# Rounding the feed-forward weights to float8 with clamp, int8 and copy on GpSimd, with means and roundings alternating

## The edit

The rounding had four arithmetic steps over two engines. `p1` on GpSimd took two instructions (multiply by the scale and add 1.5 * 2^23; clamp between that number -1 and +1), and `p2` took the number off again and wrote float8: on VectorE in the slots of attention, on ScalarE after it. Now GpSimd does all in three instructions: clamp the weight between plus and minus the mean, multiply by the scale into an int8 tile, and copy that to float8. VectorE writes the negative mean for it once for each weight. `p2` is gone, a piece's staging tile counts as free in the plan from `p1` on, and `p1` and the store may take slots in which a group is being finished ("quiet" no longer holds them). The background order was mean 0, mean 1, mod, rounding 0, rounding 1, mean 2, rounding 2; it is mean 0, mod, then mean 1 and rounding 0 piece by piece in turn, mean 2 and rounding 1 in turn, and rounding 2.

```diff
--- before.py
+++ after.py
@@ -7,6 +7,7 @@
 F32 = mybir.dt.float32
 BF16 = mybir.dt.bfloat16
 I32 = mybir.dt.int32
+I8 = mybir.dt.int8
 FP8 = mybir.dt.float8e4
 AF = mybir.ActivationFunctionType
 ALU = mybir.AluOpType
@@ -47,7 +48,6 @@
         self.uses = [0] * 4
         self.piece = {}
         self.stg_uses = [0] * 4
-        self.p1i = {}
         self.make()
 
     def bank(self, b):
@@ -78,7 +78,7 @@
         ended = len(order)
         queue, st = deque(), {"cur": None, "at": 0, "due": 0.0, "ended": ended, "one": False,
                               "now": 0}
-        scaled, meaned = set(), set()
+        scaled, placed = set(), set()
 
         def put(kind, a, b, c, first=False):
             n, cost = size[kind]
@@ -110,16 +110,13 @@
                     if J.kind == "sc":
                         scaled.add(J.a)
 
-        bg = deque()
-        for m in range(2):
-            bg.extend(("mean", m, k) for k in range(32))
+        bg = deque(("mean", 0, k) for k in range(32))
         bg.append(("sum", 0, 0))
         bg.extend(("mod", 0, k) for k in range(24, 48))
-        bg.append(("sum", 1, 0))
         for m in range(2):
-            bg.extend(("tern", m, k) for k in range(32))
-        bg.extend(("mean", 2, k) for k in range(32))
-        bg.append(("sum", 2, 0))
+            for k in range(32):
+                bg.extend((("mean", m + 1, k), ("tern", m, k)))
+            bg.append(("sum", m + 1, 0))
         bg.extend(("tern", 2, k) for k in range(32))
         later = deque()
         rest, rest_end = deque(), [-9]
@@ -134,10 +131,10 @@
             if kind == "p1":
                 if m not in scaled:
                     return False
-                self.p1i[(m, k)] = len(self.p1i)
-            if kind == "p2" and (m, k) not in self.p1i:
+            if kind == "store" and ("p1", m, k) not in placed:
                 return False
-            if kind in ("mean", "p2"):
+            placed.add((kind, m, k))
+            if kind in ("mean", "p1"):
                 held[self.piece[("mean" if kind == "mean" else "tern", m, k)][0]] = False
             self.parts[slot].append((kind, m, k))
             return True
@@ -146,7 +143,7 @@
             quiet = not rest and step > rest_end[0] + 1
             for _ in range(len(later)):
                 when, what, last = later.popleft()
-                if when <= step and quiet and part(slot, *what):
+                if when <= step and (quiet or what[0] in ("p1", "store")) and part(slot, *what):
                     bgs["under"] -= last
                 else:
                     later.append((when, what, last))
@@ -165,10 +162,11 @@
                     self.piece[(kind, m, k)] = (b, self.stg_uses[b])
                 if kind != "sum":
                     self.loads[slot].append((kind, m, k))
-                ps = {"mean": ["mean"], "tern": ["p1", "p2"], "mod": ["mod"],
+                ps = {"mean": ["mean"], "tern": ["p1", "store"][:1 + (m == 2)], "mod": ["mod"],
                       "sum": ["sum", "scale"] if m != 1 else ["sum", "vb", "scale"]}[kind]
                 for i, p in enumerate(ps):
-                    later.append((step + bgs["ahead"] + 3 * i, (p, m, k), i == len(ps) - 1))
+                    later.append((step + bgs["ahead"] + i, (p, m, k),
+                                  i == (0 if kind == "tern" else len(ps) - 1)))
 
         def queue_group(c, q):
             todo = [(c, 0, q + 1)] if q < 3 else []
@@ -388,6 +386,7 @@
     bnm = at("bnm", 2.09375, [128, 8], F32)
     rstd = at("rstd", 2.6875, [128, 48], F32)
     macc = at("macc", 206, [128, 96], F32)
+    tint = at("tint", 206.5, [128, 1024], I8)
     mstat = at("mstat", 2.34375, [128, 12], F32)
     nkm = at("nkm", 2.40625, [128, 16], F32)
     m1 = at("m1", 2.5625, [128, 16], F32)
@@ -515,8 +514,7 @@
         sem("v_vq"), sem("v_ot"))
 
     own_g = sem("own_g")
-    fills, x_normp, q_done, p1_done, xo_done = (
-        sem("fills"), sem("x_normp"), sem("q_done"), sem("p1_done"), sem("xo_done"))
+    fills, x_normp, q_done, xo_done = sem("fills"), sem("x_normp"), sem("q_done"), sem("xo_done")
 
     cent, aff, siz = sem("cent"), sem("aff"), sem("siz")
     stg_free = [sem("stg_free%d" % i) for i in range(4)]
@@ -874,15 +872,6 @@
                 norm2(g, stage)
             for g, stage in plan.qn[slot]:
                 quant(g, stage)
-            for kind, m, k in plan.parts[slot]:
-                if kind == "p2" and (slot[0] != "s" or slot[1] >= LAST):
-                    b, use = plan.piece[("tern", m, k)]
-                    if m == 2 and k >= 2:
-                        act.wait_ge(d_td[k % 2], 16 * (k // 2))
-                    act.wait_ge(p1_done, plan.p1i[(m, k)] + 1)
-                    dst = tdo[k % 2] if m == 2 else (tg, tu)[m][:, k * 1024:(k + 1) * 1024]
-                    se.activation(dst, stg[b], AF.Identity, bias=cst[:, 2:3],
-                                  saturate=False).then_inc(stg_free[b], 1)
 
         def gate_up(g):
             def size_of(i):
@@ -1053,6 +1042,8 @@
                 ve.tensor_scalar(ms[:, 0:1], bank[:, 0:1], 1.0 / (NI * D), 1e-5, ALU.mult,
                                  ALU.max).then_inc(out[J.bank], 1)
                 dve.wait_ge(out[J.bank], J.use)
+                then(ve.tensor_scalar(ms[:, 3:4], ms[:, 0:1], -1.0, None, ALU.mult))
+                wait_own()
                 ve.reciprocal(ms[:, 1:2], ms[:, 0:1]).then_inc(scale_done, 1)
 
         def taken_out(slot):
@@ -1234,15 +1225,6 @@
                 elif kind == "vb":
                     dve.wait_ge(mod_done, 40)
                     ve.tensor_scalar(bvec, modv[:, 32:40], 1.0, None, ALU.add).then_inc(vb_done, 1)
-                elif kind == "p2" and slot[0] == "s" and slot[1] < LAST:
-                    b, use = plan.piece[("tern", m, k)]
-                    if m == 2 and k >= 2:
-                        dve.wait_ge(d_td[k % 2], 16 * (k // 2))
-                    dve.wait_ge(p1_done, plan.p1i[(m, k)] + 1)
-                    dve.wait_ge(pe_turn, 32)
-                    dst = tdo[k % 2] if m == 2 else (tg, tu)[m][:, k * 1024:(k + 1) * 1024]
-                    ve.tensor_scalar(dst, stg[b], -RND, None, ALU.add,
-                                     saturate=False).then_inc(stg_free[b], 1)
 
         def between(slot):
             for g, stage in plan.ln[slot]:
@@ -1369,7 +1351,8 @@
 
     def gpsimd_program():
         pool, ge = View(nc.gpsimd), nc.gpsimd
-        rows = {"tern": 0, "own": 0, "q": 0}
+        freed = [None]
+        rows = {"own": 0, "q": 0}
 
         def load_wqk(c):
             if c >= 2:
@@ -1390,8 +1373,9 @@
                     qz = Qz[(4 * c + n) % 3]
                     pool.wait_ge(out[J.bank], J.use)
                     pool.wait_ge(km_done, c + 1)
-                    pool.wait_ge(p1_done, rows["tern"])
                     pool.wait_ge(q_done, rows["q"])
+                    if freed[0]:
+                        pool.wait_ge(stg_free[freed[0][0]], freed[0][1])
                     ge.tensor_scalar(qz[0][64:65, :], yrt[64:65, :], col[64:65, :], TOP,
                                      ALU.mult, ALU.add).then_inc(own_g, 1)
                     rows["own"] += 1
@@ -1418,13 +1402,25 @@
                     pool.wait_ge(d_stg[b], 16 * use)
                     pool.wait_ge(scale_done, m + 1)
                     pool.wait_ge(q_done, rows["q"])
-                    ge.tensor_scalar(stg[b], stg[b], mstat[:, 4 * m + 1:4 * m + 2], RND,
-                                     ALU.mult, ALU.add).then_inc(own_g, 1)
+                    ge.tensor_scalar(stg[b], stg[b], mstat[:, 4 * m:4 * m + 1],
+                                     mstat[:, 4 * m + 3:4 * m + 4], ALU.min,
+                                     ALU.max).then_inc(own_g, 1)
                     rows["own"] += 1
                     pool.wait_ge(own_g, rows["own"])
-                    ge.tensor_scalar(stg[b], stg[b], RND + 1.0, RND - 1.0, ALU.min,
-                                     ALU.max).then_inc(p1_done, 1)
-                    rows["tern"] += 1
+                    if freed[0]:
+                        pool.wait_ge(stg_free[freed[0][0]], freed[0][1])
+                    ge.tensor_scalar(tint, stg[b], mstat[:, 4 * m + 1:4 * m + 2], 1.0, ALU.mult,
+                                     ALU.mult).then_inc(own_g, 1)
+                    rows["own"] += 1
+                    if m == 2 and k >= 2:
+                        pool.wait_ge(d_td[k % 2], 16 * (k // 2))
+                    pool.wait_ge(pe_turn, 32)
+                    if m == 1:
+                        pool.wait_ge(mod_done, 48)
+                    pool.wait_ge(own_g, rows["own"])
+                    dst = tdo[k % 2] if m == 2 else (tg, tu)[m][:, k * 1024:(k + 1) * 1024]
+                    ge.tensor_copy(dst, tint, saturate=False).then_inc(stg_free[b], 1)
+                    freed[0] = (b, use)
 
         def between(slot):
             for g, stage in plan.ln[slot]:
@@ -1530,7 +1526,7 @@
 
```

(2 more changed lines are left out.)

## What the kernel has to compute

```python
def _weight_quant(w):
    scale = 1.0 / jnp.clip(jnp.mean(jnp.abs(w)), 1e-05)
    wq = jnp.clip(jnp.round(w * scale), -1.0, 1.0) / scale
    return w + jax.lax.stop_gradient(wq - w)
def _act_quant(x):
    scale = 127.0 / jnp.clip(jnp.max(jnp.abs(x), axis=-1, keepdims=True), 1e-05)
    xq = jnp.clip(jnp.round(x * scale), -128.0, 127.0) / scale
    return x + jax.lax.stop_gradient(xq - x)
def _bitlinear(x, w):
    return jnp.einsum('bsi,oi->bso', _act_quant(x), _weight_quant(w))
...
# z [8, 2048, 1024], W_qkv [3072, 1024], gate and up [4096, 1024], down [1024, 4096], all float32
mod = (_silu(c) @ wmod).reshape(8, 6, 1, -1)
sa, ca, ga, sb, cb, gb = (mod[:, i] for i in range(6))   # ga, gb: kept at least 0.25 in size
h = _layernorm(z) * (1 + ca) + sa
x = z + ga * attention(h, W_qkv)
h = _layernorm(x) * (1 + cb) + sb
out = x + gb * _bitlinear(_silu(_bitlinear(h, w_gate)) * _bitlinear(h, w_up), w_down)
```

## The kernel as it stood

| | |
|---|---|
| median of 3 runs | 1570.13 us (1569.14 to 1571.71) |
| profiled execution | 1573.53 us; span of its slowest core 1571.8 us |
| PE busy | 1398.9 us (89% of the span) |
| DVE busy | 1111.8 us (71%) |
| ACT busy | 1022.5 us (65%) |
| POOL busy | 379.9 us (24%) |
| chain that ended last | PE 67%, DVE 13%, issue 6%, ACT 4%, DMA 4%, POOL 3% |

### One profiled run, no edit

The page is one execution under the profiler, slowest core; times in us unless marked ns, Lnnn a source line. Parts: engine busy times, 40 slices in busy tenths (PEclk is TensorE's granted clock), DMA queues, the critical chain, the costliest instruction groups (busy, mean ns, idle before and its releaser), DMA issues.

```text
span 1571.8 us, 29369 instructions; the slowest of 8 cores (1556.5 to 1571.8 us)
## 1 busy us (share of the span) xinstructions
PE 1398.9 (89%) x9702; PEld 955.1 (61%) x9702; DVE 1111.8 (71%) x1794; ACT 1022.5 (65%) x1322; POOL 379.9 (24%) x341
## 2 busy tenths in 40 slices
PE   0489899999999999999757996999999999999997
PEld 0354344434453354433346785888898888988886
DVE  5667787788766656678767776768686777777561
ACT  2348777787778877888925578756657474755451
POOL 7210000001256765541214452101010000101011
PEclk9689999999999999999979997999999999999998
DMA  8926655655254644456534544506042230405043
GB/s 275 294 65 198 201 162 183 212 208 204 97 165 155 174 161 148 148 163 221 186 111 128 169 144 149 168 2 188 2 121 69 65 125 27 163 2 162 2 146 110
DMA packets 88371, 222.82 MB, mean 142 GB/s; under 512 B 8480, under 2 KB 37408, under 8 KB 88224
## 3 DMA queue, kind: packets, MB, share of 16 engines
q1 hardware_dynamic: 86208, 214.60, 42.7%
q0 software_dynamic: 1728, 6.29, 2.3%
q10 hardware_dynamic: 288, 0.07, 0.0%
HBM read 206.24 MB, written 20.97 MB: 145 GB/s over the span
## 4 chain that ended last, share of the span: by engine, by line
PE 67%; DVE 13%; issue 6%; ACT 4%; DMA 4%; SPq 3%; POOL 3%; DVEq 0%; POOLq 0%; ACTq 0%
PE psS L710 13%; PE psS L719 13%; PE psV L740 12%; PE psV L636 10%; PE psS L620 9%; PE psP L583 3%; PE psP L599 3%; DVE Dt L1065 1%; DVE Dt L1071 1%; SPq L1496 1%; POOL stg L1421 1%; DMA stg<-wg 1%; SPq L1501 1%; DMA xin<-x 1%; ACT PT L929 1%
## 5 line engine op out<-in xcount | busy, mean ns | idle before, releaser
L929 ACT ACTIVATE PT<-psS 128x1024 bf16<-128x1024 f32 x512 | 508.1, 1027 | 145.5 <-PE psS L620 139.3
L620 PE MATMUL psS<-Qz,Kz 128*128 128x512 bf16 x1024 | 309.5, 385 | 28.6 <-ACT PT L929 21.3
L636 PE MATMUL psV<-PT,Vt 128*128 128x512 bf16 x1024 | 286.6, 382 | 16.4 <-DVE Rt L1075 16.2
L719 PE MATMUL psS<-hq,tu 128*128 128x256 bf16 x2048 | 249.0, 276 | 19.7 <-DVE gup L1268 19.7
L710 PE MATMUL psS<-hq,tg 128*128 128x256 bf16 x2048 | 248.5, 275 | 9.2 <-DVE hq L1169 9.2
L740 PE MATMUL psV<-gq,dt 128*128 128x256 bf16 x2048 | 235.2, 276 | 17.3 <-DMA dt<-td 12.4
L719 PEld LDWEIGHTS psS<-hq,tu 128*128 128x128 fp8e4 x2048 | 201.8, 99 | 46.7 <-issue 21.8
L740 PEld LDWEIGHTS psV<-gq,dt 128*128 128x128 fp8e4 x2048 | 202.5, 99 | 44.7 <-issue 19.4
L710 PEld LDWEIGHTS psS<-hq,tg 128*128 128x128 fp8e4 x2048 | 202.5, 99 | 35.2 <-issue 9.9
L620 PEld LDWEIGHTS psS<-Qz,Kz 128*128 128x128 bf16 x1024 | 92.3, 98 | 167.4 <-issue 96.8
L636 PEld LDWEIGHTS psV<-PT,Vt 128*128 128x128 bf16 x1024 | 99.4, 98 | 143.2 <-issue 28.8
(11 more groups left out here) (143 smaller groups left out, 1570.7 us busy)
## 6 DMA issues: line engine op xcount, KB each, us to landing
stg<-wg SPq DMA_DIRECT2D x64, 512.0 KB, 5.7
stg<-wu SPq DMA_DIRECT2D x64, 512.0 KB, 4.9
stg<-wd SPq DMA_DIRECT2D x64, 512.0 KB, 4.7
dt<-td SPq DMA_DIRECT2D x64, 512.0 KB, 4.6
wm<-wmodT SPq DMA_DIRECT2D x48, 512.0 KB, 9.2
xin<-x SPq DMA_DIRECT2D x16, 512.0 KB, 16.3
xr<-xT SPq DMA_DIRECT2D x32, 256.0 KB, 3.4
x2d<-xr SPq DMA_DIRECT2D x32, 256.0 KB, 2.0
```

Source lines behind the costliest of these rows:

```text
L620: ins = te.matmul(bankS(2 * b + hd), Kz[c % 2][hd][:, kt * 128:(kt + 1) * 128], Qz[g % 3][hd], start=True, stop=True)
L636: ins = te.matmul((psA, psD)[hd], Vt[c % 3][:, vo:vo + 128], PT[a % NPT][:, hd * 512:(hd + 1) * 512], start=(kt == 0), stop=(kt == 15))
L719: ins = te.matmul(bankS(2 + b)[:, o_ * 256:(o_ + 1) * 256], tu[:, w:w + 128], hq[g % 2][:, db * 256:(db + 1) * 256], start=(db == 0), stop ...
L929: se.activation(PT[s % NPT], psS[:, (s % 2) * 1024:(s % 2 + 1) * 1024], AF.Exp, scale=0.125).then_inc(act_exp, 1)
```

## Expected

TensorE was taken to bound the kernel, so the change could only give back its stalls: -6 (attention) - 12 (down-weight wait) - 4 (ScalarE) + 7 (GpSimd) = -15 us, for 1555 us, between 1540 and 1574.

## On the chip

Change in run time: +1.4%.

The changed kernel is slower: 1.0138 times the time of before, with a 95% interval of 1.011 to 1.0166, some 22 us. The profiled execution took 1596.03 us, its slowest core 1594.5 us.

What follows compares the result with a forecast made beforehand.

Steps and rivals of the forecast that it cites:

- The pieces run ahead into attention: Staging tiles free after one stage, so many down pieces are rounded inside attention, the last done well before 950 us.
- GpSimd's part, charged with 7 us: Three GpSimd instructions make a piece about 3.3 us instead of 2.2; queueing near the end of attention costs 7 us.
- The opposite case that was named: Pieces take 5 us or more, scores wait for shifted queries, last down piece ends later: about 1582 us; slower 0.17.
- Which work suffers: Near the end of attention, query shifts and the first layer norm queue behind pieces on GpSimd, within the 7 us charge.
- The wait of 12.4 us for the stored down weight goes: Behind attention, TensorE's 12.4 us wait for the first load of the stored down weight disappears, counted as -12 us.
- ScalarE's relief gives 4 us more: ScalarE loses 32 instructions of 1.13 us, which sat between its other work in the second gate/up group: -4 us.
- About 6 us in attention from taking the second rounding stage off VectorE: About a third of TensorE's stalls on VectorE in attention (16.2 and 5.7 us) comes back: -6 us.
- The share of 94%: In attention, TensorE is busy about 94% of the time.

## Review

### Why the prediction was wrong

The main cause of the slowdown: the new plan rounds 19 of the 32 down-weight pieces in the last steps of attention, one about every 2.8 us, on a GpSimd that needs 3.7 us for each. The second layer norm of the first token group queues behind them, and VectorE works on part of it at half its pace beside the busy GpSimd. These pieces cost 30.4 us of attention: with them held back until attention had ended and nothing else changed, attention took 687.5 us instead of 717.9 (697.7 in the kernel before). The whole kernel gained only some 12 us by that, since a wait for the down weight came back. With all 19 in place but one GpSimd instruction in each instead of three (the copy; clamp and scaling left out), the kernel ran at 0.9959 of the time before, instead of 1.0138.

Point by point, what was forecast and what came:

- **The pieces run ahead into attention.** Right. The staging tiles come free after one stage instead of two, and the first down piece was copied at 726.8 us, where before all lay behind attention.
- **GpSimd's part, charged with 7 us: the step that failed.** A piece was put at 3.3 us, near the measured 3.7, but that was never held against the pace at which the plan gives pieces out. It gives 19 in steps 460 to 498, that is 2.1 steps of 1.34 us (686.5 us of exponentials over 512 steps in the kernel before). At 2.8 us a piece GpSimd falls behind by almost 1 us with each, and was busy for 66 of the 80 us between 740 and 820 us (14 before). The charge was 7 us; 30.4 came. The opposite case that was named, slower if a piece took 5 us or more, was right that GpSimd falls behind, but 3.7 us were enough for it, and it expected other harm: the scores did not wait longer for shifted queries, and the last down piece was done at 902 us, 62 us earlier than before.
- **Which work suffers.** The forecast named query shifts and the layer norm. TensorE's wait for query shifts stayed at 5.1 us in attention; the trace shows the layer norm, by three routes. On SyncE the load of its input stood behind waits for rounded pieces (69.4 us in all) and went out at 754.4 instead of 744.3 us; ScalarE waited 13.1 us for it with the exponentials behind, and TensorE 14.5 us behind those. On GpSimd its centring began at 790.0 instead of 771.3 us, 9.3 us after its input was ready (0.15 us before). On VectorE the 16 instructions from the centred tile to the row maximum took 17.3 instead of 8.9 us beside a busy GpSimd, a route that the lists of instructions show and no edit tested alone; the forecast had named contention as something that slows GpSimd, not VectorE. TensorE's wait for the row maximum grew from 7.7 to 19.8 us.
- **How the routes add up.** The first two are not additive: with the load issued by ScalarE nothing was won, since the result then waited for the centring (28.9 us instead of 19.8); with the centring on VectorE attention fell by 4.1 us, the whole kernel by some 9; with both, attention fell by 10.8 of the 30.4 us. Of the remaining 19.6 us, up to 7.3 can be the third route's (16.1 us for the 16 instructions, 8.8 with the pieces held), and ScalarE waited 5.5 us for the store that the load reads; the rest was not taken apart. With the pieces given out at least 4 steps apart, and 14 instead of 19 of them in attention, the queue on GpSimd was gone and attention took 697.4 us; the 16 instructions still took 17.9 us.
- **The wait of 12.4 us for the stored down weight goes, and ScalarE's relief gives 4 us more.** The wait went, and up to the first down matmul 10.7 us were won. But 9.8 us were lost behind it: the down matmuls then wait for the quantised activations, 12.8 instead of 4.9 us. With the pieces held back, the wait for the weight was there again (18.8 us), that for the activations was 5.3 us, and the stage behind as short as before (601.5 us). While TensorE waited for the weight, ScalarE and VectorE prepared the activations; the forecast counted as lost a time that the next input needed anyway. Of 16 us forecast, 0.9 remained.
- **About 6 us in attention from taking the second rounding stage off VectorE.** Right in direction: without the down pieces attention was 10.2 us shorter than before. This holds the new order of means and roundings as well, which no run took apart. The share of 94% that the forecast put TensorE's busy time at is that of the stretch up to 700 us; over all of attention, 110 to 805 us, it was 91%.

The sum that came, as a mean of the cores: -10.2 + 30.4 in attention and -10.7 + 9.8 in feed-forward, +19.3 us (spans 1563.6 to 1582.8), with some 22 us between the kernels by the ratio.

The first two routes rest on lists that are worked off in order. The Trainium skill says so of the engines ("TensorE: Matmul & The Clock Gate", under the detail of the array, engine queue depths): ScalarE, VectorE and GpSimd take their instructions strictly first in, first out. The trace agrees, with ScalarE's exponentials behind a cast that waits 13.1 us. Of DMAs the Trainium skill says ("DMA: Bandwidth & Descriptors", anatomy of one DMA) that any wait on a semaphore is made by the issuing sequencer before dispatch. The trace agrees here too: the load stood in SyncE's list for 16 us after the last store of what it reads was issued (738.24 to 754.38 us), while SyncE waited for pieces.

### What to carry to other kernels

When a change lets background work run ahead, compare the pace at which it is given out with the time that one engine needs for a piece, in the stretch where it will land; then list what else stands in the in-order lists of that engine and of the engine that issues its transfers, and compare the mean times of the other engines' instructions beside it, since a slower instruction shows in no table of waits. A wait at the start of a stage is only worth what the next input doesn't need anyway: look when the other operand is ready before counting it.

### What the runs showed of the hardware

On GpSimd the one-input instructions on 128x1024 cost nearly the same whatever the types: 1.04 us for the copy from int8 to float8, 1.12 for the scaling from float32 to int8, 1.18 for the clamp with two bounds per partition, against 1.04 for the clamp with constant bounds before. With the handovers a three-step piece is 3.7 us, more than the 3.3 us of the three instructions alone.

VectorE's instructions ran slower beside such work. The 16 instructions of the layer norm from the centred tile to the row maximum, float32 in SBUF, took 8.9 us (mean of the cores) before and 8.8 with the pieces held, where GpSimd was all but idle beside them, and 17.3 us on every core of the changed kernel, where it was busy all the time; an instruction of two 128x512 tensors among them took 1.30 instead of 0.68 us. No run shows by what mechanism.
